# Two self-attention layers of a four-layer decoder: projections in three fp32r passes, values for two pairs of heads at once, denominators one place later

### What does this kernel compute?

```python
def _attn(xq, xkv, wq, wk, wv, wo, bo):          # layers 2 and 3, d_model 128, H 16, DH 64
    q = (xq @ wq).reshape(b, sq, H, DH)
    k = (xkv @ wk).reshape(b, sk, H, DH)
    v = (xkv @ wv).reshape(b, sk, H, DH)
    w = softmax(einsum('bqhd,bkhd->bhqk', q, k) * DH ** -0.5, axis=-1)
    return einsum('bhqk,bkhd->bqhd', w, v).reshape(b, sq, H * DH) @ wo + bo

x = x + _attn(layernorm1(x), layernorm1(x), ...)  # the stage that the change touches
x = x + _attn(layernorm2(x), context, ...)
h = layernorm3(x) @ ff_w1 + ff_b1
x = x + (u * gelu(gate)) @ ff_w2 + ff_b2          # u, gate = halves of h
```

### What does the change do?

The weights of queries, keys and values are rounded to fp32r by ACT (`w_hi`), and POOL keeps the remainders (`wa_lo`), in four blocks of two pairs a layer (job WS). The normalised input is split in the same way (`h_hi` on ACT, `h_lo` on DVE) for the first norm too. QK and V are then three fp32r products each. V is done for two pairs of heads in one job, in the odd steps only, so that its matmuls are 256 columns wide instead of 128, and ACT copies 1024 columns instead of 512. DEN stands behind the last part of M in the list, instead of ahead of the third PV. Buffers move in SBUF, and the copy of context values is kept for each pair (`vbz`).

```diff
@@ self_step
         put("PV", layer, s, 1)
+        if nxt and s % 2:
+            put("V", layer, s + 1)
         if nxt:
-            put("V", layer, s + 1)
             put("M", layer, s + 1, 2)
         extra("gap2")
         put("SC", layer, s, 3)
-        if s:
-            put("DEN", layer, s - 1)
         put("PV", layer, s, 2)
         if nxt:
             put("M", layer, s + 1, 3)
+        if s:
+            put("DEN", layer, s - 1)
         if s + 2 < STEPS:
             put("QK", layer, s + 2)
         if nxt:
...
+            if s == 1:
+                beside["gap0"] = [("WS", layer, 2)]
             if s == 3:
-                beside = {"gap2": [("LNT", layer, 1, 1)]}
+                beside = {"gap0": [("WS", layer, 3)], "gap2": [("LNT", layer, 1, 1)]}
...
+            def split_weights(layer, i):
+
+                mine = slice(2 * i * P, 2 * (i + 1) * P)
+                pool.wait_ge(w_rounded, deep.count("WS", layer, i))
+                pool.tensor_tensor(wa_lo[:, :, mine], wa[:, 0:3, mine], w_hi[:, i].bitcast(F32), ALU.subtract).then_inc(w_split, 1)
...
             def project_qk(it, layer, s):
                 b, p = divmod(s, PAIRS)
                 if s == 0:
-                    pe.wait_ge(wa_loaded, 64 * (layer - LAYERS[0] + 1))
                     pe.wait_ge(deep_ready, DEEP_READY)
+                if b == 0 and p % 2 == 0:
+                    pe.wait_ge(w_split, deep.count("WS", layer, p // 2))
                 if p == 0:
                     taken(deep.item("LNT", layer, 1, b))
-                w = open_item(it)
-                for j in range(2):
-                    mm = pe.matmul(w[:, j, :], wa[:, j, p * P:(p + 1) * P], hT[:, b * T:(b + 1) * T], start=True, stop=True)
+                w, tokens = open_item(it), slice(b * T, (b + 1) * T)
+                for n in range(3):
+                    if p == 0 and n == 2:
+                        pe.wait_ge(h_split, split_norm(layer, 1, b))
+                    for j in range(2):
+                        high, low = w_hi[:, p // 2, j, p % 2 * P:(p % 2 + 1) * P], wa_lo[:, j, p * P:(p + 1) * P]
+                        left, right = ((high, h_hi), (low, h_hi), (high, h_lo))[n]
+                        mm = pe.matmul(w[:, j, :], left, right[:, tokens], start=(n == 0), stop=(n == 2), skip_group_check=True)
                 mm.then_inc(work_full, 1)
 
             def project_v(it, s):
                 b, p = divmod(s, PAIRS)
                 w = open_item(it)
+                high, low = w_hi[:, p // 2, 2, :], wa_lo[:, 2, p * P:(p + 2) * P]
                 for t in range(QT):
-                    mm = pe.matmul(w[:, 0, t * P:(t + 1) * P], hT[:, b * T + t * P:b * T + (t + 1) * P],
-                                   wa[:, 2, p * P:(p + 1) * P], start=True, stop=True)
+                    tokens = slice(b * T + t * P, b * T + (t + 1) * P)
+                    for n, (left, right) in enumerate(((h_hi, high), (h_hi, low), (h_lo, high))):
+                        mm = pe.matmul(w[:, t // 2, t % 2 * 2 * P:(t % 2 + 1) * 2 * P], left[:, tokens], right,
+                                       start=(n == 0), stop=(n == 2), skip_group_check=True)
                 mm.then_inc(work_full, 1)
...
                 ins = act.activation(hT[:, dst], w[:, 0, :], ACT.Identity, bias=cols[:, c:c + 1], scale=cols[:, g:g + 1])
-                if norm == 2 and layer > 1:
+                if norm < 3 and layer > 1:
                     ins = act.activation(h_hi[:, dst], w[:, 0, :], ACT.Identity, bias=cols[:, c:c + 1], scale=cols[:, g:g + 1])
                 ins.then_inc(work_free[it.slot], 1)
+
+            def round_weights(layer, i):
+
+                act.wait_ge(wa_loaded, 64 * (layer - LAYERS[0] + 1))
+                if layer > LAYERS[0]:
+                    act.wait_ge(out_full, deep.count("XA", layer - 1, 3))
+                act.activation(w_hi[:, i], wa[:, 0:3, 2 * i * P:2 * (i + 1) * P], ACT.Copy).then_inc(w_rounded, 1)
...
                     elif what == "V":
                         w = filled(it)
-                        act.activation(v2[:, i % 2].rearrange("p t c -> p (t c)"), w[:, 0, :],
+                        act.activation(v2[:, i // 2 % 2].rearrange("p (a t) c -> p a (t c)", a=2), w[:, :, :],
                                        ACT.Copy).then_inc(work_free[it.slot], 1)
...
-                    elif what == "LNT" and i == 2 and layer > 1:
+                    elif what == "LNT" and i < 3 and layer > 1:
                         dst = slice(u * T, (u + 1) * T)
                         dve.wait_ge(work_free[it.slot], it.free())
                         dve.tensor_tensor(h_lo[:, dst], hT[:, dst], h_hi[:, dst].bitcast(F32), ALU.subtract).then_inc(h_split, 1)
```

More of the change, by code:

```diff
@@ L38 @@
 EPS = 1e-5
-ARENA = 134
+ARENA = 150
 LN_NAMES = ["l0n1", "l0n2", "l0n3", "l1n", "l2n1", "l2n2", "l2n3", "l3n1", "l3n2", "l3n3"]
@@ L375, in deep_order @@
         21: {"start": [("F", 1, 0, 0)], "end": [("F", 1, 1, 0)]},
-        22: {"start": [("OUT", 1, 0)], "mid": [("LS", 2, 1, 0)], "end": [("LR", 2, 1, 0)]},
+        22: {"start": [("OUT", 1, 0)], "mid": [("LS", 2, 1, 0)], "end": [("LR", 2, 1, 0), ("WS", 2, 0)]},
         23: {"start": [("LZ", 2, 1, 0)], "mid": [("LNT", 2, 1, 0)]},
@@ L390, in deep_order @@
     put("M", 2, 0, 1)
+    put("WS", 2, 1)
     put("V", 2, 0)
@@ L419, in deep_order @@
             if s == 13:
-                beside = {"gap0": [("LZ", layer, 2, 0)], "gap1": [("U", layer, 0, 1)], "gap2": [("LNT", layer, 2, 0)]}
+                beside = {"gap0": [("LZ", layer, 2, 0)], "gap1": [("U", layer, 1, 1)], "gap2": [("LNT", layer, 2, 0)]}
             if s > 13:
-                beside = {"gap1": [("U", layer, 1, s - 14)]}
+                beside = {"gap1": [("U", layer, s - 14, 15 - s)]}
             self_step(layer, s, beside)
@@ L460, in deep_order @@
         if more:
+            put("WS", layer + 1, 0)
             norm(layer + 1, 1, 0)
+            put("WS", layer + 1, 1)
         put("F", layer, 0, 1)
@@ L516, in weighed, with split_norm @@
         return self.count("AP", sec, s, QT - 1 if sec == 0 else 0)
+def split_norm(layer, n, b):
+    return ((layer - LAYERS[0]) * 2 + n - 1) * B + b + 1
 def pair_no(layer, s):
@@ L592, in program @@
         rec4 = sb("rec4", [P, T // 32])
-        wa = sb("wa", [P, 4, PAIRS * P])
         wb = sb("wb", [P, 4, PAIRS * P])
@@ L630, in program @@
         lo2 = at("lo2", [P, 2, 2, T], F32R)
-        v2 = at("v2", [P, 2, QT, P])
+        v2 = at("v2", [P, 2, QT, 2 * P])
         raw2 = at("raw2", [P, 2, T])
@@ L639, in program @@
         g_lo = at("g_lo", [P, B, H * S], F32R)
+        pts_at = place[0]
         pts = at("pts", [P, 2, CH * P])
@@ L642, in program @@
         shared_top = place[0]
+        place[0] = pts_at
+        w_hi = at("w_hi", [P, PAIRS // 2, 3, 2 * P], F32R)
+        assert place[0] <= shared_top
+        place[0] = shared_top
         e2 = at("e2", [P, 4, CH * P])
-        vbz = at("vbz", [P, 2, B, 2 * CH * P])
+        vbz = at("vbz", [P, PAIRS, B, 2 * P])
         w_l3m = at("w_l3m", [P, 3 * F])
         mrow2 = at("mrow2", [P, 2, T], F32R)
+        wa_at = place[0]
+        wa = at("wa", [P, 4, PAIRS * P])
+        place[0] = wa_at
+        wa_lo = at("wa_lo", [P, 3, PAIRS * P], F32R)
         place[0] = 0
@@ L714, in program @@
         h_split = sem("h_split")
+        w_rounded = sem("w_rounded")
+        w_split = sem("w_split")
         st2_full = sem("st2_full")
@@ L926, in _ @@
                     scale_pair(layer, i)
+                elif what == "WS":
+                    split_weights(layer, i)
                 elif what == "SM":
@@ L1020, in weigh_pair @@
                 if u == 0:
-                    taken(deep.item("V", layer, s))
+                    taken(deep.item("V", layer, s // 2 * 2))
                     if n:
@@ L1027, in weigh_pair @@
                         pe.wait_ge(o_taken, ASTEPS)
+                c = s % 2 * P
                 for h in range(2):
-                    mm = pe.matmul(oacc[h * HB:(h + 1) * HB, 0, :], v2[:, s % 2, u, h * HB:(h + 1) * HB], probs2[:, u, h, :],
+                    mm = pe.matmul(oacc[h * HB:(h + 1) * HB, 0, :], v2[:, s // 2 % 2, u, c + h * HB:c + (h + 1) * HB], probs2[:, u, h, :],
                                    start=(u == 0), stop=(u == QT - 1), skip_group_check=True, tile_position=(0, h * HB))
@@ L1077, in fold_values @@
                     parts = chunk_parts(c)
-                    at_ = (half * CH + c) * P
                     for q in parts:
                         p = 4 * half + q
-                        mm = pe.matmul(w[:, c // 4, (c % 4) * P:(c % 4 + 1) * P], vbz[:, p % 2, b, at_:at_ + P],
+                        mm = pe.matmul(w[:, c // 4, (c % 4) * P:(c % 4 + 1) * P], vbz[:, p, b, (c - q) * P:(c - q + 1) * P],
                                        wb[:, 3, p * P:(p + 1) * P], start=(q == parts[0]), stop=(q == parts[-1]))
@@ L1090, in score_cross @@
                 if k % (2 * QT) == 0:
```

(8 more changed lines are left out.)

### Where does the old version spend its time?

The page is one execution under the profiler, slowest core; times in us unless marked ns, Lnnn a source line. Parts: engine busy times, 40 slices in busy tenths (PEclk is TensorE's granted clock), DMA queues, the critical chain, the costliest instruction groups (busy, mean ns, idle before and its releaser), DMA issues.

```text
span 1056.7 us, 13850 instructions
## 1 busy us (share of the span) xinstructions
PE 916.8 (87%) x5276; PEld 553.8 (52%) x5276; DVE 667.2 (63%) x1204; ACT 462.6 (44%) x629; POOL 371.4 (35%) x264
## 2 busy tenths in 40 slices
PE   5998986778786899999999778889999999997786
PEld 2556643344453455554555467554555555555774
DVE  6778755565654666657656588547665676656863
ACT  5454452355432544454444324234455444443341
POOL 2242210000000465545445534106654645545330
PEclk9899996899887999999999979889999999998899
DMA  6000001003000200000000050000000000000000
GB/s 215 11 21 21 14 7 34 0 7 102 15 1 1 70 1 1 1 2 1 1 1 1 1 150 1 1 1 1 1 1 2 1 1 1 1 2 1 1 1 20
DMA packets 14301, 18.73 MB, mean 18 GB/s; under 512 B 1851, under 2 KB 11164, under 8 KB 14108
## 3 DMA queue, kind: packets, MB, share of 16 engines
q1 hardware_dynamic: 14236, 17.85, 5.6%
HBM read 14.58 MB, written 0.52 MB: 14 GB/s over the span
## 4 chain that ended last, share of the span: by engine, by line
PE 67%; DVE 23%; ACT 5%; issue 4%; POOL 1%; DVEq 0%; POOLq 0%
PE st L1013 11%; PE oacc L1029 11%; PE work L970 5%; PE work L987 4%; PE work L1291 3%; PE work L977 3%; PE oacc L1050 3%; PE oacc L1268 3%; DVE mneg L1664 2%; DVE mneg L1719 2%; PE oacc L1280 2%; PE work L1098 2%; PE oacc L1120 2%; DVE peak L1598 2%; PE work L1134 2%
## 5 line engine op out<-in xcount | busy, mean ns | idle before, releaser
L1719 DVE TENSOR_REDUCE mneg<-work 128x2 f32<-128x1024 f32 x128 | 156.0, 1222 | 99.9 <-PE work L987 99.6
L1395 ACT ACTIVATE probs<-st 128x1024 f32<-128x1024 f32 x128 | 131.0, 1023 | 97.3 <-PE st L1013 97.3
L894 POOL TENSOR_TENSOR psum<-psum,probs 128x1024 f32<-128x1024 f32 x64 | 151.0, 2359 | 63.5 <-ACT probs L1395 59.5
L894 POOL TENSOR_TENSOR psum<-probs 128x1024 f32<-128x1024 f32 x32 | 76.3, 2383 | 205.7 <-ACT probs L1395 205.7
L1029 PE MATMUL oacc<-probs,v 128*64 128x512 f32 x512 | 137.4, 615 | 0.0
L905 POOL TENSOR_TENSOR x_res<-x_res,rows 128x512 f32<-128x512 f32 x20 | 25.8, 1289 | 184.7 <-DVE z L1560 178.3
L1715 DVE TENSOR_TENSOR lo<-work,hi 128x1024 fp32r<-128x1024 f32 x32 | 39.2, 1225 | 72.9 <-ACT hi L1464 72.8
L1664 DVE TENSOR_REDUCE mneg<-work 128x8 f32<-128x616 f32 (+4 forms) x55 | 50.9, 943 | 33.6 <-PE work L1204 21.8
L987 PE MATMUL work<-hi 64*128 64x512 f32 x256 | 65.3, 506 | 6.9 <-DVE lo L1715 5.2
L970 PE MATMUL work<-hT,wa 128*128 128x512 f32 x128 | 65.1, 632 | 0.6 <-DVE rden L1589 0.2
L1013 PE MATMUL st<-hi 64*128 64x512 f32 x256 | 59.9, 459 | 4.0 <-ACT probs L1395 3.7
(11 more groups left out here) (226 smaller groups left out, 1901.2 us busy)
## 6 DMA issues: line engine op xcount, KB each, us to landing
kp<-k SPq DMA_DIRECT2D x32, 64.0 KB, 2.0
wa<-wts_in SPq DMA_DIRECT2D x2, 832.0 KB, 6.5
wb<-wts_in SPq DMA_DIRECT2D x1, 1344.0 KB, 11.6
rows<-rows_in SPq DMA_DIRECT2D x1, 896.0 KB, 6.6
w_l3m<-wts_in SPq DMA_DIRECT2D x1, 768.0 KB, 4.4
w_l2m<-wts_in SPq DMA_DIRECT2D x1, 768.0 KB, 4.1
ks<-k SPq DMA_DIRECT2D x32, 19.5 KB, 1.8
x_res<-x_in SPq DMA_DIRECT2D x2, 256.0 KB, 4.1
```

Of the source, the lines that this page charges most:

```text
L894: pool.tensor_tensor(total, one, probs2[:, u], ALU.add).then_inc(pair_added, 1)
L1395: act.activation(probs2[:, u], st[:, :, :], ACT.Exp, scale=HB ** -0.5).then_inc(st2_taken, 1)
L1719: dve.tensor_reduce(mneg[:, u, 0:HB + 1:HB], w[:, :, :], AX.X, ALU.max, negate=True).then_inc(work_free[it.slot], 1)
```

### How fast was the old version?

| | before |
|---|---|
| time, median of 3 runs | 1053.07 us (1052.98 to 1054.78) |
| the profiled execution's own time | 1058.51 us |
| its span | 1056.7 us |
| PE busy, share of the span | 916.8 us, 87% |
| DVE busy | 667.2 us, 63% |
| ACT busy | 462.6 us, 44% |
| POOL busy | 371.4 us, 35% |
| PE matmuls L970 (QK projections), 128 records | 65.1 us busy |
| PE matmuls L977 (V projections), 256 records | 37.9 us busy |

### What did the forecast say?

The prediction took PE as the bound in the self-attention steps of layers 2 and 3. From 1053 us it took 32 us of savings and added 35 us of waits: 1056 us, between 1040 and 1066.

### Did it help?

The edit cost 2.1% of the run time.

The changed kernel is slower: 1076.01 us (1071.76 to 1078.97) against 1053.91 us for the kernel before, a ratio of 1.0207 with a 95% interval of 1.0169 to 1.0245.

The account below looks back on a forecast made before the run.

Parts of the forecast that it names:

- The new wait: Before QK in layers 2 and 3: PE stands about 1.15 us in 26 steps for the maxima's reduction, 30 us.
- The gains that were to pay for it: PE time saved in QK (16 us), V (10 us) and G's wait for the copy (6 us), together 32 us.
- The projection of queries and keys: QK in six fp32r passes takes about 1.4 us instead of 1.92; 32 projections give back some 16 us.
- Paired values: V for two pairs takes 1.6 us instead of 2.2, 10 us; eight G steps without V give 6 us.
- DVE at 13.77 us of 20: Self-attention steps of layers 2 and 3: PE is the bound, busy 19.79 of 20 us, with DVE at 13.77.
- The rival named as strongest: Wait for maxima mostly absorbed as DVE gives later results earlier; half of 30 us goes, about 1040 us; faster 0.38.
- the 33 us put on it: QK's wait for the last maxima: 30 us in 26 steps, plus some 3 us where norm work delays DVE.

### Why was the prediction wrong?

The main cause of the measured 22 us is the place of the denominators in the list of jobs. Behind the last maxima they push the projection of queries and keys into the PSUM buffer that those maxima have just filled, and PE stands until DVE has reduced it: 28.5 us in 26 waits in the trace of the changed kernel, none before. With the denominators alone put back, the changed kernel took 1052.8 us, the time of the kernel before (ratio 1.0003, 0.9981 to 1.0024). With that move alone in the old kernel it took 1083.8 us (ratio 1.0311). The prediction said slower, but by 3 us, 1056 us, with 1066 us as the upper end; the measured time was 1076 us. Below, a plain step is one in the middle of a layer without norm work, and the chain is the chain of waits that ended last.

- **The new wait was right in kind, place and size.** The prediction derived from the turn of the two buffers that PE would stand about 1.15 us in 26 steps, 30 us in all. The trace shows 26 waits of 1.1 us. What they cost was less, as told below.
- **The gains that were to pay for it were the step that failed.** The prediction set 32 us of saved PE time against the wait, as if each microsecond of PE taken from a PE-bound step shortened it. Without the wait, the three passes and the paired values together gain nothing: 1052.8 us against 1054.2 us, inside the interval.
- **The projection of queries and keys was mis-sized.** It was put at 1.4 us, six passes at the 0.23 us between two passes of the scores, against the 1.92 us that it held PE before. In the changed kernel the passes run 0.23 to 0.29 us apart, and a projection takes 1.6 to 1.7 us on the chain. That is 10 us of PE time at 0.3 us for 32 projections, not 16.
- **Paired values took PE time as forecast, but not wall time.** Twelve passes took 1.61 us for two pairs, against 2.2 us. But the saving falls into every second step, and the cost into the others. Steps with values have 0.5 us more of PE and wait 0.4 us longer for a copy of 1.03 us instead of 0.61; at 16.75 us they are 0.6 us longer than before (denominators put back). Steps without values lose 1.1 us of matmuls, a wait of 0.75 us and 0.3 us of the projection, about 2.1 us, but are only 0.64 us shorter, 15.49 us. The two cancel.
- **The missing 1.5 us of those steps is for the most part the DVE chain.** The prediction took DVE at 13.77 us of 20 as having room. It has, on average, but maxima, the sums for the denominators (2.4 us) and the next maxima follow each other without a pause for 4.8 us, and PE without the value projections reaches the end of this row too early and waits. With the denominators put back, PE still waits 1.29 us there. With these sums also cut to one head, which makes the row 0.86 us shorter, the steps without values fell to 14.62 us, those with values stayed at 16.74 us, and the kernel took 1043.0 us (ratio 0.9861 to the kernel before, 0.9816 to 0.9906). With a multiplication of 2 us added to these halved sums, which makes the row 1 us longer than with full sums, five steps without values grew by 0.94 to 0.97 us and five by 2.4 to 2.5 us, where a fall of the granted clock behind the longer wait came on top; plain steps with values grew by nothing. So this limit was tested from both sides.
- **The rival named as strongest, that the wait is mostly absorbed by other waits, fell.** In the old kernel the wait came on top in full, 1.29 us a plain step (16.13 to 17.42 us). In the changed kernel it was mostly absorbed in the steps without values (0.30 us paid), since these waited for DVE already, and paid in full in the others (1.29 us). So the move cost 23 us there (1076.0 against 1052.8 us) and not the 33 us put on it. This error of 10 us and the 32 us of gains that did not come point opposite ways, which is why the sum missed by no more than 20 us.

Not settled: the profiles place 18 of the 22 us in the two layers (9 us each). Where the other 4 us lie isn't shown, as the two profiled executions lie off their medians in opposite directions (1058.5 us against 1053.9, and 1071.8 us against 1076.0).

### What carries over to other kernels?

Where jobs take buffers in turn, moving a job past another swaps the buffers of the two, and the jobs behind them find another job's output in the buffer that they take: ask which job now waits for which reader before counting the work. Work taken from a busy engine pays only up to the longest unbroken row on the next engine, so price a step with the work gone, not with the average share of the other engine. Merging two jobs into one of double width makes steps unequal; price the long and the short one apart, with the longer copy in the first and the next limit in the second.

### What did the runs show of the hardware?

- A DVE `tensor_scalar` of 16 columns (128x16, fp32, SBUF to SBUF) took between 174 ns and 2.27 us, median 1.99 us, in a run that multiplied so once in the sums of each step. In one step it lay beside an addition on POOL of 2.37 us (818.31 to 820.68) and ended at 820.72. A `tensor_reduce` that writes the same 16 columns at the same place took 170 ns on average. Lines of the two groups, first of the run that multiplies, then of the run that reduces in its place (busy us, mean ns | idle before):

```profile
L1632 DVE TENSOR_SCALAR dsum<-dsum 128x16 f32<-128x16 f32 x32 | 43.7, 1367 | 1.1
```

```profile
L1632 DVE TENSOR_REDUCE dsum<-dsum 128x16 f32<-128x16 f32 x32 | 5.4, 170 | 1.1
```

  The Trainium skill, page "SBUF — State Buffer", section "Who interferes with whom", says that DVE and GpSimd share a pair of SBUF ports as an exclusive lock, that `tensor_scalar` can enter modes that need it and that `tensor_reduce` on trn2 never does. These two runs agree: 1367 ns against 170 ns on average for the same 16 columns.
- An fp32r pass of 128 columns is hardly cheaper than one of 256: twelve took 1.50 and 1.61 us. Plain fp32 of 128 columns took 1.10 us for the same four outputs, so three fp32r passes lost to it until the width was doubled.
- In the run that multiplies (denominators put back, 1077.1 us) PE stood six times for 2.25 or 2.26 us within a stage at full clock. Behind five of these waits the granted clock fell to 0.50 (1.2 GHz) for a stretch of 2 us, and behind one of them a projection took 2.79 us instead of 1.59; behind the sixth it stayed at 1.00 (2.4 GHz). The 26 waits of 1.1 us in the changed kernel left it at 1.00 in the middle of both layers.
